# Projecting q and k for two batches at once in a fused graph and attention kernel, with two batches as the unit of order

### What does this kernel compute?

```python
h = relu(layernorm(x))
x = x + (einsum('nm,bmd->bnd', adj, h) @ W0 + b0)
h = relu(layernorm(x))
q, k, v = (h @ Wq + bq, h @ Wk + bk, h @ Wv + bv)      # split into 8 heads
s = q @ k.T / sqrt(32) + (1 - adj) * -1e9
x = x + (softmax(s) @ v) @ Wo + bo
```

### What was edited?

The transposed input of the projections, `h1t_s`, gets room for two batches side by side. From batch 3 to batch 30 q and k are projected for two batches together: `project_pair` makes one half of the features (g) of q or k for both batches, in 6 matmuls of 512 columns into one whole bank. ScalarE moves a bank in one operation of 128x512 in place of two of 128x256. VectorE and GpSimd split in as many pieces of the same size as before. The order of every engine is now written for a turn of two batches (`pair`), and the first and last steps are written out anew. Batches 0, 1, 2 and 31 are still projected alone.

```diff
-        h1t_s = sb("h1t_s", [P, 2, K, N], f32r)
-        qk_f = sb("qk_f", [P, 2, G * N])
+        h1t_s = sb("h1t_s", [P, 2, K, 2, N], f32r)
+        qk_f = sb("qk_f", [P, 4, 2, N])
...
+            def stack_part(b, j, done):
+
+                p = b.slot(2)
+                for t in range(2):
+                    wait(sp, qk_lo[t], b.count(1, done))
+                wait(sp, qk_mm, b.count(H, 2 * j + 2 - 2 * H))
+                for r in range(4):
+                    src = qk_s[HD * j:HD * (j + 1), p, :, :, :].rearrange("p t s n -> p (t s) n")
+                    q_part, k_part = r % 2, 2 + r // 2
+                    sp.dma_start(
+                        qk_st[HD * r:HD * (r + 1), p, :, j, :].bitcast(f32),
+                        src[:, q_part:k_part + 1:k_part - q_part, :].bitcast(f32),
+                    ).then_inc(stacked[p][j], 16)
...
+            def pair_low_part(b, t, g):
+
+                wait(pool, qk_hi[t], b.count(1, 1 + g))
+                part = slice(N * g, N * (g + 1))
+                rest(qk_s[:, :, t, LO, part], qk_f[:, 2 * t + g, :, :], qk_s[:, :, t, HI, part], qk_lo[t])
+
+            def h1t_low_part(b):
+
+                wait(pool, h1t_hi, b.count(1, 1))
+                rest(h1t_of(b)[:, LO], h1t[:, :, :], h1t_of(b)[:, HI], h1t_lo)
...
+            def h1t_high_part(b, done):
+
+                wait(dve, h1t_f, b.count(1, 1 - H1T_FROM_PSUM))
+                wait(dve, v_mm, b.count(1, -1))
+                for t in range(2):
+                    wait(dve, qk_proj[t], b.count(1, done))
+                nc.vector.tensor_copy(h1t_of(b)[:, HI], h1t[:, :, :]).then_inc(h1t_hi, 1)
...
+            def pair_move(b, t, g, col, bank):
+
+                wait(act, qk_proj[t], b.count(1, 1 + g))
+                wait(act, qk_lo[t], b.count(1, 0))
+                nc.scalar.activation(qk_f[:, 2 * t + g, :, :], bank[:, :, :], ACT.Identity,
+                                     bias=col[:, g:g + 1]).then_inc(qk_full[t], 1)
...
+            def project_pair(b, t, g, w, bank):
+
+                wait(pe, h1t_hi, b.count(1, 2))
+                wait(pe, h1t_lo, b.count(1, 2))
+                product(bank[:, :, :], lambda s, k: w[:, s, k, P * g:P * (g + 1)],
+                        lambda s, k: h1t_s[:, s, k, :, :], K).then_inc(qk_proj[t], 1)
...
-            def step(b, n):
...
+            def pair(b):
+                scores(b.plus(-1), None, 3)
+                pe.wait_ge(v_ready, b.count(1, 1))
+                project_pair(b, 0, 0, wq_s, d_ps[1])
+                pe.wait_ge(h1t_f, b.plus(1).count(1, 1 - H1T_FROM_PSUM))
+                project_pair(b, 0, 1, wq_s, d_ps[0])
+                pe.wait_ge(qk_full[0], b.count(1, 1 - H1T_FROM_PSUM))
+                project_pair(b, 1, 0, wk_s, d_ps[1])
+                scores(b.plus(-1), None, 4)
+                pe.wait_ge(qk_full[0], b.count(1, 2 - H1T_FROM_PSUM))
+                project_pair(b, 1, 1, wk_s, d_ps[0])
+                scores(b.plus(-1), None, 5)
+                transpose_probs(b.plus(-1), 0)
+                pe.wait_ge(qk_full[1], b.count(1, 1 - H1T_FROM_PSUM))
+                transpose_sums(b.plus(-2), d_ps[1])
+                scores(b.plus(-1), None, 6)
+                transpose_probs(b.plus(-1), 1)
+                pe.wait_ge(qk_full[1], b.count(1, 2 - H1T_FROM_PSUM))
+                graph_product(b.plus(2), d_ps[0])
+                transpose_probs(b.plus(-1), 2)
+                pe.wait_ge(zt_ready, b.plus(-2).count(1, 1))
+                aggregate(b.plus(3), d_ps[1])
+                transpose_probs(b.plus(-1), 3)
+                scores(b.plus(-1), None, 7)
+                transpose_probs(b.plus(-1), 4)
+                pe.wait_ge(x1_ready, b.plus(2).count(1, 1))
+                project_v(b.plus(1), d_ps[0])
+                transpose_probs(b.plus(-1), 5)
+                transpose_probs(b.plus(-1), 6)
+                scores(b, None, 0)
+                pe.wait_ge(yt_f, b.plus(3).count(1, 1 - YT_FROM_PSUM))
+                output_product(b.plus(-2), d_ps[1])
+                transpose_probs(b.plus(-1), 7)
+                scores(b, None, 1)
+                pe.wait_ge(v_ready, b.plus(1).count(1, 1))
+                transpose_h1(b.plus(2), d_ps[0])
+                pe.wait_ge(x2_ready, b.plus(-2).count(1, 1))
+                transpose_sums(b.plus(-1), d_ps[1])
+                scores(b, None, 2)
                 transpose_probs(b, 0)
+                scores(b, None, 3)
+                weighted(b.plus(-1))
                 transpose_probs(b, 1)
+                scores(b, None, 4)
                 transpose_probs(b, 2)
+                scores(b, None, 5)
+                pe.wait_ge(h1t_f, b.plus(2).count(1, 1 - H1T_FROM_PSUM))
+                graph_product(b.plus(3), d_ps[0])
                 transpose_probs(b, 3)
+                scores(b, None, 6)
+                pe.wait_ge(zt_ready, b.plus(-1).count(1, 1))
+                aggregate(b.plus(4), d_ps[1])
+                scores(b, None, 7)
                 transpose_probs(b, 4)
                 transpose_probs(b, 5)
+                pe.wait_ge(x1_ready, b.plus(3).count(1, 1))
+                output_product(b.plus(-1), d_ps[0])
+                pe.wait_ge(yt_f, b.plus(4).count(1, 1 - YT_FROM_PSUM))
+                project_v(b.plus(2), d_ps[1])
+                scores(b.plus(1), None, 0)
                 transpose_probs(b, 6)
                 transpose_probs(b, 7)
+                pe.wait_ge(x2_ready, b.plus(-1).count(1, 1))
+                transpose_h1(b.plus(3), d_ps[0])
+                scores(b.plus(1), None, 1)
+                scores(b.plus(1), None, 2)
+                weighted(b)
...
-            steps(step)
+            for m in range(2, 13):
+                pair(Batch(2 * m + 1))
             drain()
```

More of the change, by code:

```diff
@@ L268, in fill, with lead_in @@
                 stack(Batch(2))
-            def step(b, n):
[L271 to L281, removed]
+            def lead_in():
+                b = Batch(5)
+                next_x(b.plus(1))
+                b = Batch(7)
+                next_x(b)
+                next_x(b.plus(1))
+                stack_part(b.plus(-4), 0, 2)
+                stack_part(b.plus(-4), 1, 2)
+                stack_part(b.plus(-4), 2, 2)
@@ L298, in _ @@
             fill()
-            steps(step)
+            lead_in()
+            for m in range(4, 15):
+                pair(Batch(2 * m + 1))
+            lead_out()
             drain()
@@ L396, in fill @@
             def fill():
[L397 to L402, removed]
+                u0, u1, u2, u3, u4, u5, u6, u7, u8, u9, u10 = (Batch(u) for u in range(0, 11))
+                power(u0, 0, h0_f)
+                scaled(u0, 0)
+                shifted(u1, 0)
+                power(u1, 0, h0_f)
+                scaled(u1, 0)
@@ L465, in drain @@
-            def drain():
[L466 to L473, removed]
+                shifted(u1, 1)
+                power(u1, 1, h1_ready)
@@ L475, in _ @@
             fill()
-            steps(step)
+            for m in range(2, 12):
+                pair(Batch(2 * m + 1))
             drain()
@@ L546, in qk_high_part, with pair_high_part @@
                     wait(dve, stacked[r][j], b.turn(2, 64, 0))
-                nc.vector.tensor_copy(qk_s[:, r, t, HI, :], qk_f[:, t, :]).then_inc(qk_hi[t], 1)
+                nc.vector.tensor_copy(qk_s[:, r, t, HI, :],
+                                      qk_f[:, 2 * t, :, :].rearrange("p g n -> p (g n)")).then_inc(qk_hi[t], 1)
+            def pair_high_part(b, t, g):
+                wait(dve, qk_full[t], b.count(1, 1 + g - H1T_FROM_PSUM))
+                for batch in (b, b.plus(1)):
+                    for j in range(J):
+                        wait(dve, stacked[batch.slot(2)][j], batch.turn(2, 64, 0))
+                nc.vector.tensor_copy(qk_s[:, :, t, HI, N * g:N * (g + 1)],
+                                      qk_f[:, 2 * t + g, :, :]).then_inc(qk_hi[t], 1)
+            def h1t_high_part(b, done):
[4 more added lines that the diff above has]
+                nc.vector.tensor_copy(h1t_of(b)[:, HI], h1t[:, :, :]).then_inc(h1t_hi, 1)
             def high_first(c):
@@ L710, in fill @@
             def fill():
[L711 to L716, removed]
+                u0, u1, u2, u3, u4, u5, u6, u7, u8 = (Batch(u) for u in range(0, 9))
+                stats_x(u0)
+                gather(u0, 0)
+                shifted(u0, 0)
+                stats_x(u1)
+                gather(u1, 0)
                 adj_low_part()
@@ L1011, in fill @@
             def fill():
-                b, c, d, e, f = (Batch(u) for u in range(5))
+                u0, u1, u2, u3, u4, u5, u6, u7, u8, u9 = (Batch(u) for u in range(0, 10))
                 adj_high_part()
@@ new lines, in fill @@
+                move_v(u1, d_ps[1])
+                exponentials(u0, 0, 1)
+                move_h1t(u2)
+                exponentials(u0, 0, 2)
+                move_probs(u0, 0)
+                exponentials(u0, 0, 3)
```

(200 more changed lines are left out.)

1405 lines of the change are left out of this document (917 added, 488 removed).

### What did one profiled run look like?

One profiled execution on the slowest core, in us unless ns is written; L12 is line 12 of the kernel. 1 busy time (PEld: TensorE's weight loads), 2 busy tenths in 40 slices (PEclk: granted clock), 3 DMA queues, 4 the chain that ended last, 5 costly groups with the idle time before them and its releaser, 6 DMA issues.

```text
span 555.6 us, 17368 instructions
## 1 busy us (share of the span) xinstructions
PE 545.5 (98%) x5084; PEld 505.7 (91%) x5084; DVE 489.1 (88%) x1981; ACT 488.0 (88%) x1546; POOL 397.3 (71%) x510
## 2 busy tenths in 40 slices
PE   7899999999999999999999999999999999999997
PEld 6888999999999999999999999999999999999985
DVE  4788988889888889888889888889888889888997
ACT  4689989889898889899989899889889889898994
POOL 5876777787787787787777787777777787775410
PEclk9999999999999999999999999999999999999999
DMA  6188668667667766768766668765768666667771
GB/s 196 42 182 194 146 157 189 140 153 169 152 153 175 161 150 151 170 151 189 153 161 146 157 150 186 174 144 139 163 150 181 151 162 151 154 139 173 152 181 69
DMA packets 53117, 86.87 MB, mean 156 GB/s; under 512 B 10272, under 2 KB 12064, under 8 KB 53024
## 3 DMA queue, kind: packets, MB, share of 16 engines
q1 hardware_dynamic: 53024, 85.76, 67.2%
HBM read 10.23 MB, written 8.39 MB: 34 GB/s over the span
## 4 chain that ended last, share of the span: by engine, by line
PE 93%; ACT 2%; DVE 2%; issue 1%; DMA 1%; POOL 0%; SPq 0%; DVEq 0%; POOLq 0%
PE d_ps L1169 47%; PE pt_ps L1235 20%; PE s_ps L1223 12%; PE o_ps L1254 10%; PE d_ps L1195 2%; DMA xt<-in_x_dram 1%; ACT probs L998 1%; PE d_ps L1242 1%; ACT h L949 0%; PE s_ps L1298 0%; DVE st L564 0%; PE o_ps L1169 0%; PE s_ps L1169 0%; DVE x L586 0%; ACT probs_t L1008 0%
## 5 line engine op out<-in xcount | busy, mean ns | idle before, releaser
L998 ACT ACTIVATE probs<-s_ps,nmax 128x256 f32<-128x256 f32 x512 | 237.8, 483 | 8.2 <-DVE nmax L610 4.6
L610 DVE CUSTOM_DVE_ANT_0 s_ps<-s_ps,far 128x256 f32<-128x256 f32 x512 | 205.5, 447 | 33.6 <-PE s_ps L1223 32.2
L1235 PE MATMUL pt_ps<-ident,probs 128*128 128x128 f32 x1024 | 148.5, 273 | 0.4 <-ACT probs_t L1008 0.3
L1008 ACT ACTIVATE probs_t<-pt_ps 128x512 f32<-128x512 f32 x160 | 98.1, 615 | 26.0 <-PE pt_ps L1235 25.1
L1235 PEld LDWEIGHTS pt_ps<-ident,probs 128*128 128x128 f32 x1024 | 117.1, 140 | 2.3 <-ACT probs L998 1.2
L1223 PE MATMUL s_ps<-qk_st 128*128 128x256 f32 x512 | 113.9, 306 | 0.0
L998 ACT ACTIVATION_READ_ACCUMULATOR probs<-s_ps,nmax 128x1 f32 x512 | 110.4, 216 | 0.0
L319 POOL TENSOR_TENSOR attn_s<-attn,attn_s 128x512 fp32r<-128x512 f32 x31 | 43.4, 1398 | 65.0 <-DVE attn_s L535 65.0
L1223 PEld LDWEIGHTS s_ps<-qk_st 128*128 128x128 f32 x512 | 78.0, 191 | 12.2 <-issue 11.1
L319 POOL TENSOR_TENSOR qk_s<-qk_f,qk_s 128x512 fp32r<-128x512 f32 x60 | 77.6, 1294 | 14.6 <-DVE qk_s L547 14.6
L610 DVE DVE_READ_ACCUMULATOR2_ANT nmax<- 128x1 f32 x512 | 71.2, 139 | 0.0
(11 more groups left out here) (126 smaller groups left out, 1021.9 us busy)
## 6 DMA issues: line engine op xcount, KB each, us to landing
qk_st<-qk_s SPq DMA_DIRECT2D x512, 128.0 KB, 2.5
xt<-in_x_dram SPq DMA_DIRECT2D x32, 256.0 KB, 3.2
out_dram<-x SPq DMA_DIRECT2D x31, 256.0 KB, 2.9
adj_nat<-in_adj_dram SPq DMA_DIRECT2D x1, 256.0 KB, 2.9
w_in<-in_L_gnn_weight_dram SPq DMA_DIRECT2D x1, 256.0 KB, 5.1
w_in<-in_L_gnn_Wk_dram SPq DMA_DIRECT2D x1, 256.0 KB, 6.8
w_in<-in_L_gnn_Wq_dram SPq DMA_DIRECT2D x1, 256.0 KB, 7.0
w_in<-in_L_gnn_Wv_dram SPq DMA_DIRECT2D x1, 256.0 KB, 7.2
```

Of the source, the lines that this page charges most:

```text
L610: last = nc.vector.tensor_tensor_reduce(bank[:, c, :], bank[:, c, :], far[:, c, :], 1.0, BIG, ALU.add, ALU.min, nmax[:, b.slot(2), h, c:c ...
L998: last = nc.scalar.activation(probs[:, h % 4, c, :], s_ps[h % S_BANKS][:, c, :], ACT.Exp, bias=nmax[:, b.slot(2), h, c:c + 1], scale=-1.0, ...
L1008: nc.scalar.activation(probs_t[:, b.slot(2), h, :, :], pt_ps[h % 2][:, :, :], ACT.Copy).then_inc(pt_out[h % 2], 1)
L1235: last = nc.tensor.transpose(pt_ps[h % 2][:, d, P * c:P * (c + 1)], probs[:, h % 4, c, P * d:P * (d + 1)], ident[:, :])
```

### What were the times without the change?

| what | before |
|---|---|
| time, median of 3 (range) | 557.21 us (556.71 to 558.85) |
| the profiled execution, its span | 557.44 us, 555.6 us |
| TensorE (matmul) busy | 545.5 us, 98% of the span |
| TensorE weight loads busy | 505.7 us, 91% |
| VectorE busy | 489.1 us, 88% |
| ScalarE busy | 488.0 us, 88% |
| GpSimd busy | 397.3 us, 71% |
| chain of waits that ended last, TensorE's share | 93% |
| TensorE idle between 100 and 500 us | 0.5 us |
| ScalarE move of q or k out of PSUM, 128x256 | 473 and 508 ns each, 4 a batch |
| ScalarE move of v out of PSUM, 128x512 | 595 ns |

### Faster or slower?

Run time went up by 2.5%.

The changed kernel takes 570.82 us (median of 4, 569.99 to 572.99) against 556.96 us beside it: the ratio is 1.0248, 95% interval 1.021 to 1.0286. It is 13.9 us slower.

What follows compares the result with a forecast made beforehand. TensorE was taken to bound the kernel. Wider matmuls (0.3 to 0.6 us) and fewer switches (0.32 us) gave 0.6 to 0.9 us a pair, 9 to 13 us over 14 pairs, less 2 us: 549.0 us, range 544.5 to 556.0.

Steps and rivals of the forecast that it cites:

- TensorE bounds the kernel, and what it no longer does comes off the end as long as the others feed it: Middle of the kernel: TensorE is busy 465.17 of 466 us, so work it no longer does shortens the run if fed.
- The gain from matmuls of 512 columns in place of 256: q and k projections of two batches: 24 matmuls in place of 48 save 0.3 to 0.6 us.
- The gain from fewer switches between transposes and products: TensorE's order over two batches: 14 switches in place of 18, at 0.08 us each, save 0.32 us.
- The first scores of a pair find their stacked rows with 2 us to spare: Start of a pair: q and k of both batches are stacked late, in one burst, yet rows come 2 us early.
- 2 us are enough for new short waits and the rewritten ends: Whole run: 2 us are taken off the gain for new short waits and the rewritten ends.
- VectorE at some 92% of a shorter turn: Two-batch turn: VectorE keeps its work of about 29.8 us, some 92% of the shorter turn.
- ScalarE's gain of 1.5 us in two batches: ScalarE's moves out of the banks: two of about 490 ns become one of about 600 ns, saving some 1.5 us.
- The rewritten first and last steps: Ends of the kernel: their cost was covered, together with new short waits, by the 2 us taken off.
- The strongest way to the other side: Each pair: TensorE stalls about 1 us, ends cost more, about 562 us; slower by over 0.5% had chance 0.09.

### Why was the prediction wrong?

The main cause of the outcome: the new order projects, splits and stacks q and k of two batches at once through `qk_s`, a buffer with room for only those two. VectorE can't write the high parts of the next pair before the last DMA that copies rows out of the buffer has landed. So a round is 6.75 us of splitting into high and low parts, then 35 issues in the one DMA queue, 24.0 us on average, then 2.9 us to landing: 33.7 us in all, and in 9 of ten rounds the next high part followed within 0.2 us. TensorE has 32.96 us of work in that time, and a pair took 33.88 us. Just under it lies a second limit: VectorE, held up in its order by the four projections, frees the bank of the softmax sums late, and the next aggregation waits 0.45 us a pair for it (still 0.39 us with half of the stacking DMAs left out).

The runs that show it: two more short DMAs a pair in the queue made the kernel 10.5 us slower (581.34 us, one run). Leaving out half of the stacking DMAs took 3.6 us off (567.26 us against 570.82). Letting VectorE spread the softmax sums ahead of a minimum in place of behind it changed nothing by itself (571.61 us). Both together took 7.5 us off (563.30 us). That it is the size of the buffer that closes the loop was read from what released the high parts; a kernel with a larger one was not run.

Point by point:

- "TensorE bounds the kernel, and what it no longer does comes off the end as long as the others feed it": right as a condition, and the condition failed. Waiting grew by 16.4 us over the run.
- The gain from matmuls of 512 columns in place of 256, put at 0.3 to 0.6 us a pair: right at its lower bound. The 13 ns over a column a cycle stay once per matmul (227 ns against 2 x 119.6), which is 0.30 us a pair and 4.2 us in all. With the matmuls put back to 256 columns in the new order the kernel took 572.74 us, 1.9 us more in the medians and 3.9 us in the profiled spans.
- The gain from fewer switches between transposes and products, put at 0.32 us a pair: this step failed. There is no such cost. A transpose takes 109 ns; the record books 0.08 us less on the last group of a run and 0.08 us more on what follows. With 109 ns for every transpose and no price for a switch, two batches before come to 33.26 us, as measured, and the pair after to 32.96 us, although it has four switches fewer. Of the 0.6 to 0.9 us forecast, a third to a half was this artefact.
- The first scores of a pair find their stacked rows with 2 us to spare, and 2 us are enough for new short waits and the rewritten ends: this step failed most. It asked when the first rows would be ready and not when the buffer would be free again. It gave no time for the queue: issues start 0.69 us apart on average, so the 35 of a round take 24.0 us, and with 6.75 us of splitting and 2.9 us to landing the round of 33.7 us is longer than TensorE's 32.96 us of work. The waits cost 9.2 us more in the regular pairs alone.
- VectorE at some 92% of a shorter turn, and ScalarE's gain of 1.5 us in two batches: neither engine's load sets the time. With the minima cut to half their width (VectorE 51.6 us less busy) the kernel took 569.17 us, and with the exponentials cut to half (ScalarE 40.5 us less busy) 568.51 us; the pair stayed at 33.85 and 33.95 us. ScalarE did not gain either: a move of 128x512 out of the bank took 0.69 us and not 0.60, which leaves 1.2 us of the 1.5, and the new order gives it 202 moves of transposed probabilities in place of 160, and it is busy for 501 us in place of 488.
- The rewritten first and last steps: put within the 2 us, they cost 7.2 us. Between batch 28 and 30, 1.2 of the 3.21 us of waiting stood at scores that had no stacked rows yet, and with half of the stacking DMAs left out the 3.21 became 1.45 us; but they became 1.79 us too in the kernel with two more DMAs a pair, so how much of them is the queue's is not shown. At the way into the pairs TensorE waits for stacked rows once for 1.34 us. The rest of those 7.2 us was not isolated and stays open.
- The strongest way to the other side that was named, TensorE stalling about 1 us in each pair for an exponential or for stacked rows, had the right size: the waits were 0.93 us a pair. The place was not the one named: half of it (0.45 us) was the aggregation waiting for VectorE to free its bank, and TensorE stood for stacked rows for only 0.6 us in all between 100 and 480 us. The stacking acts by way of VectorE, whose high parts must wait for it. And 562 us was too low, because the gain set against the waits was 0.30 us a pair and not 0.6 to 0.9, and the ends cost more.

### What carries over to other kernels?

When two turns of a kernel are merged, list each buffer that is now filled and emptied once for both, and add up its whole round: fill, every issue in the queue, landing, next fill. A queue that stands still for 4 of 16.6 us has slack only as long as it may work at any time; after the merge it stood still for 9 of 33.9 us and yet set the pace, because that time had become part of the round. And add up the bounding engine's work by distances between starts until the sum meets the measured turn; a step cost that is read from one neighbour only may be a place where the record books time.

### What was not expected of the hardware?

- The high parts of q and k, 128x512 elements each, took 427 to 430 ns on VectorE in the changed kernel where no large GpSimd operation ran beside them, and longer by how much they overlapped GpSimd's low part: 620 ns with 331 ns of overlap, 1034 ns with 746, 1269 ns with 986. In the new order the last three of a pair mostly start while the low part before runs, so the median of all of them in the regular pairs is 638 ns, where it was 421 ns before. In each such case the cast ended some 285 ns after the low part. Two of the 44 started just ahead of a low part instead: they took 428 and 417 ns, and it was the low part that took longer, 1551 and 1412 ns in place of 1290. The Trainium skill, "SBUF — State Buffer", section "SBUF: two separate sides", says that GpSimd and VectorE (in a mode that uses two ports, or with two inputs in SBUF) share a port pair that whichever starts first holds for its whole instruction, while the other is fully blocked; the trace agrees, in both directions. The longer casts lie inside the 6.75 us of the round.
- An issue in the DMA queue took 0.60 us for 128 KB from SBUF to SBUF and 0.59 us for 4 KB: it does not go by bytes. Of the stacking DMAs one in twenty (26 of 512) took over 0.7 us, up to 1.84 us. Where the loop binds, such an issue has no slack to fall into; how much of the pair's length they made was not measured.
